# Earlier bias load, other banks for the dispatch and another order of the expert rounds in a vision tower layer

**Profiler page.** The page is one execution under the profiler, slowest core; times in us unless marked ns, Lnnn a source line. Parts: engine busy times, 40 slices in busy tenths (PEclk is TensorE's granted clock), DMA queues, the critical chain, the costliest instruction groups (busy, mean ns, idle before and its releaser), DMA issues.

```text
span 254.6 us, 8017 instructions
## 1 busy us (share of the span) xinstructions
PE 236.4 (93%) x3352; PEld 206.0 (81%) x3352; DVE 174.0 (68%) x395; ACT 120.7 (47%) x237; POOL 58.1 (23%) x66
## 2 busy tenths in 40 slices
PE   7899889999999999999999999979876979889995
PEld 7899679998888998888799889858665879876662
DVE  3646725787857777966788785797975366666773
ACT  5553644355451455634245546174576244553331
POOL 8802401223611112540113361153200000000000
PEclk9999999999999999999999999999999799999999
DMA  6933968830049822015900595754996000002222
GB/s 200 355 49 90 314 186 155 233 130 3 0 102 186 198 100 82 4 23 153 158 1 3 214 399 138 170 80 109 215 214 129 5 3 5 3 3 82 85 82 86
DMA packets 36153, 30.20 MB, mean 119 GB/s; under 512 B 21542, under 2 KB 32022, under 8 KB 36118
## 3 DMA queue, kind: packets, MB, share of 16 engines
q1 hardware_dynamic: 32822, 28.90, 44.4%
q10 hardware_dynamic: 3296, 0.79, 1.6%
HBM read 23.28 MB, written 4.35 MB: 109 GB/s over the span
## 4 chain that ended last, share of the span: by engine, by line
PE 73%; SPq 9%; DVE 6%; DMA 4%; issue 4%; ACT 1%; POOL 0%; DVEq 0%
PE bank L386 23%; PE bank L376 19%; PE bank L723 6%; SPq L321 5%; PE bank L485 5%; PE bank L467 4%; PE bank L704 4%; PE bank L752 4%; DMA f_bias_sb<-L_ffn_bias 4%; PE bank L651 3%; PE bank L499 2%; SPq L274 1%; PE bank L521 1%; PE bank L526 1%; PE bank L523 1%
## 5 line engine op out<-in xcount | busy, mean ns | idle before, releaser
L1371 POOL TENSOR_TENSOR score<-score,row_max 128x512 f32<-128x512 f32 x16 | 16.8, 1049 | 70.7 <-DVE row_max L1073 70.7
L1019 DVE TENSOR_TENSOR xT_low<-bank,xT_high 128x512 fp32r<-128x512 f32 x32 | 20.6, 686 | 17.2 <-ACT xT_high L794 17.0
L794 ACT CAST xT_high<-bank 128x512 fp32r<-128x512 f32 x32 | 17.4, 595 | 18.7 <-PE bank L376 18.7
L815 ACT COPY h<-bank 128x256 f32<-128x256 f32 x16 | 6.0, 373 | 25.0 <-DVE stat L1029 25.0
L376 PE MATMUL bank<-ident,x_sb 128*128 128x128 f32 x128 | 17.0, 275 | 0.5 <-ACT f_biasT L790 0.4
L1330 DVE COPY mixed<-bank 128x512 f32<-128x512 f32 x16 | 11.1, 692 | 8.4 <-PE bank L376 8.4
L790 ACT COPY mixed<-bank 128x512 f32<-128x512 f32 x16 | 9.4, 586 | 15.4 <-PE bank L376 15.4
L376 PE MATMUL bank<-ident,interT_a 128*128 128x128 f32 x64 | 15.6, 285 | 0.9 <-DVE interT_b L772 0.9
L467 PE MATMUL bank<-k_bd,q_eo 128*32 128x128 f32 x512 | 15.6, 274 | 0.0
L376 PEld LDWEIGHTS bank<-ident,x_sb 128*128 128x128 f32 x128 | 14.1, 141 | 1.8 <-issue 1.6
L723 PE MATMUL bank<-inner_bd,f_sb 64*128 64x128 f32 x256 | 15.1, 274 | 0.0
(11 more groups left out here) (159 smaller groups left out, 591.7 us busy)
## 6 DMA issues: line engine op xcount, KB each, us to landing
x_sb<-x SPq DMA_DIRECT2D x16, 512.0 KB, 5.7
f_sb<-L_ffn_f SPq DMA_DIRECT2D x32, 128.0 KB, 4.4
v_bd<-v_scratch SPq DMA_DIRECT2D x16, 136.0 KB, 4.3
v_scratch<-v_sb SPq DMA_DIRECT2D x8, 256.0 KB, 2.2
f_early<-L_ffn_f SPq DMA_DIRECT2D x4, 512.0 KB, 5.4
out<-y_sb SPq DMA_DIRECT2D x16, 128.0 KB, 1.7
k_bd<-kT SPq DMA_DIRECT2D x14, 128.0 KB, 2.6
v_bd<-v_scratch SPq DMA_DIRECT2D x14, 120.0 KB, 3.1
```

The source lines that it names most:

```text
L794: nc.scalar.copy(dst, bank[i][:, :]).then_inc(high_done[i] if done is None else done, 1)
L1019: nc.vector.tensor_tensor(dst, bank[i][:, :], high_part.bitcast(F32), ALU.subtract).then_inc(copied[i], 1)
L1371: nc.gpsimd.tensor_tensor(rows, rows, row_max[:, t, :].unsqueeze(2).broadcast_to([P, 16, KEYS]), ALU.subtract).then_inc(shifted, 1)
```

**Old kernel.**

| | before |
|---|---|
| time, median of 3 | 256.41 us (254.56 to 258.27) |
| profiled execution | 256.52 us, span 254.6 us |
| TensorE busy | 236.4 us, 93% |
| VectorE busy | 174.0 us, 68% |
| ScalarE busy | 120.7 us, 47% |
| mean granted clock of TensorE | 0.993 |

**Reference program.**

```python
h = einsum('bhid,oi,od->bho', x, weighted_sum, weight)
h = h + attn(layernorm(h))              # 13 neighbours, softmax, projection
g = layernorm(h).reshape(B, 16, 32, 256)
logits = einsum('bgtd,des->bgtes', g, controller) + tie
perm = (logits == max(logits, axis=-3)) # one token of 32 for each expert
dispatched = einsum('bgtd,bgtes->bgesd', g, perm)
inner = relu(einsum('bgesd,desf->bgesf', dispatched, f1) + bias)
intermediate = einsum('bgesf,esfd->bgesd', inner, f2)
h = h + einsum('bgesd,bgtes->bgtd', intermediate, perm)
```

**Patch.**

- The four loads of the expert bias are issued before the controller weights; TensorE turns the bias ahead of the qkv weights, and VectorE instead of ScalarE copies it out.
- Of the x tiles of batch 1 only the first is issued before `spread_kv(0)`; the other three are issued in it, behind the spread keys.
- The last routing adds the ties into the SBUF tensor `score` instead of in place in its bank, and takes maximum and pick from there; the pick has a semaphore of its own. Its turned pick goes to bank 0 instead of bank 2.
- From dispatch 2 on, the dispatches use the sets (0, 1, 4, 5), (6, 7, 3, 2), (1, 4, 5, 6), (7, 3, 2, 0) and the last two again. The pick of batch 3 is turned before dispatch 4 instead of before dispatch 5. From dispatch 3 on VectorE copies rows 0 and 1 and ScalarE rows 2 and 3.
- `expand(1)`, `expand(2)` and `expand(3)` each run between the two `contract` calls of the round before.

```diff
-        ROUTE2, PERM2, ROUTE3, PERM3 = (3, L3), (3, L3 + 1), (2, L2 + 2), (2, L2 + 3)
+        ROUTE2, PERM2, ROUTE3, PERM3 = (3, L3), (3, L3 + 1), (2, L2 + 2), (0, XN_TURN[0] + 2)
...
-        ROW_BANKS = ((4, 5, 6, 7), (4, 5, 6, 7), (0, 1, 4, 5), (6, 7, 3, 0), (1, 4, 5, 6), (7, 3, 0, 1), (4, 5, 6, 2), (7, 3, 0, 1))
+        ROW_BANKS = ((4, 5, 6, 7), (4, 5, 6, 7), (0, 1, 4, 5), (6, 7, 3, 2), (1, 4, 5, 6), (7, 3, 2, 0), (1, 4, 5, 6), (7, 3, 2, 0))
...
                 for g in range(2 if first else 4):
                     sp.dma_start(k_bd[32 * g:32 * g + 32, :, g, PAD:PAD + SEQ], kT[32 * g:32 * g + 32, :, :]).then_inc(k_spread, 16)
-                if not first:
+                if first:
+                    load_x(1, X0[1], range(1, TILES))
+                else:
...
+            for q4 in range(4):
+                sp.dma_start(f_bias_sb[q4:SLOTS:4, :].rearrange("g (j f) -> g j f", j=2),
+                             f_bias.rearrange("e s f -> (e s f)").rearrange("(g j q f) -> q g j f", j=2, q=4, g=8)[q4]).then_inc(f_bias_loaded, 16)
             sp.dma_start(ctl_sb[:, :, :], controller.rearrange("(k p) e s -> p k (e s)", p=P)).then_inc(ctl_loaded, 16)
...
-            load_x(1, X0[1])
-            for q4 in range(4):
-                sp.dma_start(f_bias_sb[q4:SLOTS:4, :].rearrange("g (j f) -> g j f", j=2),
-                             f_bias.rearrange("e s f -> (e s f)").rearrange("(g j q f) -> q g j f", j=2, q=4, g=8)[q4]).then_inc(f_bias_loaded, 16)
+            load_x(1, X0[1], (0,))
             spread_kv(0, WIDE0, 4, True)
...
+            pe.wait_ge(f_bias_loaded, 64)
+            turn4(0, X0[0] + 4, [f_bias_sb[0:32, :]])
             for n in (1, 0, 2):
                 turn_qkv_weights(n)
...
-            pe.wait_ge(f_bias_loaded, 64)
-            turn4(0, X0[0] + 5, [f_bias_sb[0:32, :]])
             turn_x(1, 0, after(PREP, jobs_in(0)[0]))
...
             dispatch(2)
             dispatch(3)
-            dispatch(4)
             turn_perms(3, *PERM3)
-            dispatch(5)
-            dispatch(6)
-            dispatch(7)
+            for i in range(4, 8):
+                dispatch(i)
...
             expand(0)
-            expand(1)
             for rnd in range(4):
                 contract(0, rnd)
+                if rnd < 3:
+                    expand(rnd + 1)
                 contract(1, rnd)
-                if rnd < 2:
-                    expand(rnd + 2)
...
-            take_dispatched(act, nc.scalar.copy, 3, (0, 1, 3))
-            take_dispatched(act, nc.scalar.copy, 4, (1, 3))
             keep_perms(3, *PERM3)
-            take_dispatched(act, nc.scalar.copy, 5, (0, 2))
-            take_dispatched(act, nc.scalar.copy, 6, (1, 3))
-            take_dispatched(act, nc.scalar.copy, 7, (1, 3))
+            for i in range(3, 8):
+                take_dispatched(act, nc.scalar.copy, i, (2, 3))
...
             odd_experts(0)
-            odd_experts(1)
             for n in range(16):
                 take_contracted(act, nc.scalar.copy, n, 0)
-                if n in (3, 7):
-                    odd_experts(n // 4 + 2)
+                if n in (1, 5, 9):
+                    odd_experts(n // 4 + 1)
...
-            route_ties(*ROUTE3)
-            route_max(3, ROUTE3[0])
-            route_pick(3, ROUTE3[0])
+            k, job = ROUTE3
+            logits = flat(score[:, 0, :, :]).rearrange("p (g t) -> p g t", t=GROUP)
+            dve.wait_ge(filled[k], job + 1)
+            nc.vector.tensor_tensor(logits, by_group(k), tie[:, :].unsqueeze(1).broadcast_to([P, SEQ // GROUP, GROUP]),
+                                    ALU.add).then_inc(copied[k], 1)
...
-            take_dispatched(dve, nc.vector.tensor_copy, 3, (2,))
-            take_dispatched(dve, nc.vector.tensor_copy, 4, (0, 2))
-            take_dispatched(dve, nc.vector.tensor_copy, 5, (1, 3))
-            take_dispatched(dve, nc.vector.tensor_copy, 6, (0, 2))
-            take_dispatched(dve, nc.vector.tensor_copy, 7, (0, 2))
+            for i in range(3, 8):
+                take_dispatched(dve, nc.vector.tensor_copy, i, (0, 1))
```

More of the change, by code:

```diff
@@ L49 @@
 X0 = (0, 0)
+XN0 = (5, 4)
 WIDE0 = 2
@@ L202, in build @@
         xn2_ready = sem("xn2_ready")
-        tied, gmax_done = sem("tied"), sem("gmax_done")
+        tied, gmax_done, last_picked = sem("tied"), sem("gmax_done"), sem("last_picked")
         f1_loaded = [sem(f"f1_loaded{i}") for i in range(4)]
@@ L235, in last_proj @@
             return (1, PREP[1] + L01 + 2 + t // 2) if t % 2 else (4, LW + 2 + t // 2)
-        ROW_BANKS = ((4, 5, 6, 7), (4, 5, 6, 7), (0, 1, 4, 5), (6, 7, 3, 0), (1, 4, 5, 6), (7, 3, 0, 1), (4, 5, 6, 2), (7, 3, 0, 1))
-        ROW_JOB0 = (XN_TURN[0] + 1, XN_TURN[1] + 1, L2 + 4, L3 + 2, LW + 4, LW + 2, LW, LW)
+        ROW_BANKS = ((4, 5, 6, 7), (4, 5, 6, 7), (0, 1, 4, 5), (6, 7, 3, 2), (1, 4, 5, 6), (7, 3, 2, 0), (1, 4, 5, 6), (7, 3, 2, 0))
+        ROW_JOB0 = (XN_TURN[0] + 1, XN_TURN[1] + 1, L2 + 3, L3 + 2, LW + 4, LW + 2, LW, LW)
         def row_tile(i, c):
             k = ROW_BANKS[i][c]
-            return k, ROW_JOB0[k] + sum(k in banks for banks in ROW_BANKS[:i])
+            return k, ROW_JOB0[k] + sum(k in banks for banks in ROW_BANKS[:i]) + (1 if k == PERM3[0] and i > 2 else 0)
         def perm_rows(b):
@@ L252, in f1_part @@
             return f1_early[:, rnd, k, :, :] if rnd < 2 else f1_late[:, n, :, :] if n < 3 else f1_last
-        ROW_END = [ROW_JOB0[k] + sum(k in banks for banks in ROW_BANKS) for k in range(8)]
+        ROW_END = [ROW_JOB0[k] + sum(k in banks for banks in ROW_BANKS) + (1 if k == PERM3[0] else 0) for k in range(8)]
         MIX0 = [n + (2 if k in (4, 5) else 0) for k, n in enumerate(ROW_END)]
@@ L269, in _, with load_x @@
         def _(sp):
-            def load_x(b, waits):
-                for t in range(TILES):
+            def load_x(b, waits, tiles=range(TILES)):
+                for t in tiles:
                     if waits is not None:
@@ L507, in turn_perms @@
                     pe.wait_ge(copied[2], jobs_in(b)[1] + 9)
-                else:
-                    k, routed = (ROUTE2, ROUTE3)[b - 2]
-                    pe.wait_ge(copied[k], routed + 1)
+                elif b == 2:
+                    pe.wait_ge(copied[ROUTE2[0]], ROUTE2[1] + 1)
+                else:
+                    pe.wait_ge(last_picked, 1)
                 turn4(i, job, [permT[:, t * P:(t + 1) * P] for t in range(4 * b, 4 * b + 4)])
@@ L575, in _ @@
                     if t == 0:
-                        room(i, X0[i] + 4)
+                        room(i, XN0[i])
                     last = nc.tensor.transpose(bank[i][:, t * P:(t + 1) * P], xn[:, t, i * P:(i + 1) * P], ident[:, :])
@@ L579, in _ @@
                         last.then_inc(filled[i], 1)
-            wide_first(2, HIGH0[0] + 5, after(X0, 5), WIDE0)
+            wide_first(2, HIGH0[0] + 5, after(XN0, 1), WIDE0)
             for r in (3, 0, 1):
@@ L905, in _ @@
             for i in range(2):
-                high(i, X0[i] + 4, xnT_high[:, i, :])
+                high(i, XN0[i], xnT_high[:, i, :])
             qkv_high(2)
@@ L920, in _ @@
             queries(1, WIDE0)
-            take(0, X0[0] + 5, f_biasT[:, :], bank[0][:, 0:32])
             for b in range(3):
@@ L1173, in _ @@
             nc.vector.tensor_tensor(var_eps[:, 3:4], mean_var[:, 3:4, 1], var_eps[:, 3:4], ALU.add).then_inc(eps_added, 1)
+            dve.wait_ge(filled[0], X0[0] + 5)
+            nc.vector.tensor_copy(f_biasT[:, :], bank[0][:, 0:32]).then_inc(copied[0], 1)
             normalise_first(3, rstd_ready)
@@ L1300, in _ @@
             take_dispatched(dve, nc.vector.tensor_copy, 1, (3,))
-            route_ties(*ROUTE3)
-            route_max(3, ROUTE3[0])
-            route_pick(3, ROUTE3[0])
-            take_dispatched(dve, nc.vector.tensor_copy, 2, (3,))
-            take_dispatched(dve, nc.vector.tensor_copy, 3, (2,))
-            take_dispatched(dve, nc.vector.tensor_copy, 4, (0, 2))
-            take_dispatched(dve, nc.vector.tensor_copy, 5, (1, 3))
-            take_dispatched(dve, nc.vector.tensor_copy, 6, (0, 2))
-            take_dispatched(dve, nc.vector.tensor_copy, 7, (0, 2))
+            k, job = ROUTE3
[3 more added lines that the diff above has]
+                                    ALU.add).then_inc(copied[k], 1)
+            dve.wait_ge(copied[k], job + 1)
+            nc.vector.tensor_reduce(gmax[:, :], logits, AX.X, ALU.max).then_inc(gmax_done, 1)
+            dve.wait_ge(gmax_done, BATCH)
+            nc.vector.tensor_tensor(permT[:, SEQ * 3:SEQ * 4].rearrange("p (g t) -> p g t", t=GROUP), logits,
+                                    gmax[:, :].unsqueeze(2).broadcast_to([P, SEQ // GROUP, GROUP]), ALU.is_equal).then_inc(last_picked, 1)
+            take_dispatched(dve, nc.vector.tensor_copy, 2, (3,))
+            for i in range(3, 8):
+                take_dispatched(dve, nc.vector.tensor_copy, i, (0, 1))
             def even_experts(rnd):
@@ L1319, in _ @@
             even_experts(0)
```

(5 more changed lines are left out.)

**After the run.** The edit cost 0.59% of the run time.

| | before | after |
|---|---|---|
| time, median of 20 | 256.14 us | 257.52 us (256.24 to 259.70) |
| ratio | 1 | 1.0059 (95% interval 1.0037 to 1.0081) |
| profiled execution | span 254.6 us | 257.02 us, span 255.2 us |
| TensorE busy | 236.4 us | 238.2 us |
| mean granted clock | 0.993 | 0.984 |

The kernel became slower by 1.4 us; the prediction was 252.3 us. The two profiled spans differ by only 0.6 us: the profiled execution of the kernel before took 0.4 us more than its median, that of the kernel after 0.5 us less. The clock differs as well: over its 20 runs the changed kernel has a median granted clock of 0.984 and never one above 0.993, while in 29 runs of the kernel before, taken beside the experiments, the median is 0.993 and 12 have 0.999 or 1.000.

The account below looks back on a forecast made before the run. TensorE, busy for 93% of the span, was taken as the bound. Minus 1.2, minus 2.6, minus 0.8 and plus 0.4 made minus 4.2 us of 256.41 us: 252.3 us predicted, 8 times in 10 between 250.0 and 255.0 us.

Parts of the forecast that it names:

- The expert bias: Before the x tiles: loads issued before the controller weights end TensorE's 0.76 us wait and 0.37 us for ScalarE's copy; minus 1.2 us.
- The dispatch: 186.50 to 198.20 us: dispatch 3 starts at once, then two VectorE copies, about 1.3 us, set the pace; minus 2.6 us.
- part of the 1.41 us kept: In the dispatch: some of TensorE's unexplained 1.41 us wait stays within the worked-out end near 195.4 us.
- The clock behind it: First expert round, before at a granted clock of 0.50: a denser dispatch may hold the clock; minus 0.8 us.
- The order of the rounds: Second product after the first expert round: waits for addition and ReLU, replacing earlier idle time; plus 0.4 us.
- The exchange of waits: Behind the first expert round: about 1.8 us for addition and ReLU replaces 1.53 us of idle TensorE.
- The way to the other side: Dispatch and expert rounds: both stalls stay, 1.8 us wait added, later rounds stall 0.5 us each, clock falls; near 257 us.

**Why the prediction was wrong.**

The kernel became slower by 0.59% (256.14 to 257.52 us), where minus 4.2 us had been forecast. **The main cause is the new order of the expert rounds.** Put alone into the kernel before it cost 2.5 us (ratio 1.0097, interval 1.0057 to 1.0136); taken alone out of the changed kernel it turned the loss of 0.59% into a gain of 0.49% (ratio 0.9951, interval 0.9921 to 0.9982). Against the forecast two terms failed by more than 2 us each, that order and the dispatch. (The terms add up to 252.2 us; the forecast was given as 252.3 us.) The four terms of the sum, one by one:

- **The expert bias, forecast minus 1.2 us: right.** TensorE turned the next x tile at 36.28 us instead of 37.67 us, and 1.24 us of it were still there at dispatch 2. Over all traces the gain at that x tile is 0.8 to 1.5 us, since the wait of 0.76 us for the bias loads, which the forecast counted, does not stand in each trace with the old place. Changes to bias and dispatch together ran 1.3 us faster than the kernel before (ratio 0.9951), and the dispatch part alone 0.15 us, within its uncertainty, which leaves about 1.1 us for the bias. The bias part was not run alone.
- **The dispatch, forecast minus 2.6 us: this term failed.** The mechanism inside the dispatch came as told: dispatches follow each other 1.4 us apart and the last begins 1.0 us earlier in the kernel with that part alone. But 24 products into dispatch 7 TensorE stops, for nothing that the profile shows, and this stop does not have a length, it has an end: 197.39 us before and 197.46 us with the dispatch part alone, so that the stop grew from 1.41 to 2.51 us. Measured gain: 0.15 us at a ratio of 0.9994 (0.9961 to 1.0027). What sets the end is the loads of the second expert weights (f2), which keep the DMA engines full (a share of about 1.1) until about 194.7 us before and 193.3 us after; the end comes some 2.6 us later in both. With 2 MB of these 4 MB left out the stop vanished. The prediction had written "part of the 1.41 us kept", as if the stop were a fixed cost. Its pace was right: without the stop dispatch 7 would have ended at about 195.2 us (it began at 194.00 us, and a whole dispatch takes 1.17 us), where 195.4 us had been worked out; with it, it ended at 198.0 us.
- **The clock behind it, forecast minus 0.8 us: nothing.** With a stop of 2.22 us the granted clock still fell to 0.50 and the first expert round took 3.5 us, where its products take 2.1 us at 1.00. Holding the clock would have brought next to nothing here, which the forecast had left out. In the kernel with the order alone, and in one that gave TensorE other work during the wait for the ReLU, it stayed at 1.00 through this round, and TensorE stopped for 1.22 and 0.95 us at 117 products instead: from the end of the stop in dispatch 7 to the product behind that place it took 4.15 and 3.98 us at a clock of 1.00, and 4.03 us in the kernel before at 0.50.
- **The order of the rounds, forecast plus 0.4 us, measured plus 2.5 us: this term failed.** The exchange of waits was told right: a wait of 1.76 us for addition and ReLU came (1.8 us forecast), and the 1.53 us of idle TensorE in round 1 went. Two things were left out. The first is the clock. Behind the new wait it fell to 0.50, and the next 32 second products took 3.27 us (3.46 us with the order alone) instead of 1.92 us, about 1.4 us more. With TensorE kept turning the identity through the same wait they took 2.06 us at a clock of 1.00; with the order alone and with half of f2 left out the clock had stood at 1.00 through dispatch 7 and the first round and fell only behind this wait. So the bare wait brings the fall, and not what went before it. What the fall costs is smaller: from these products to the last stage that trace takes 0.4 us less, because short stops come up in the later rounds. That kernel was at 1.0010 instead of 1.0059, 1.3 us better; most of this is not the clock but an earlier dispatch (0.3 us) and the end (0.8 us). The second is the end: in the profiles of the changed kernel, of the order alone, of the changed kernel with half of f2 and of the one with only round 1 put back, the last store lands in 2.5 to 2.7 us instead of 1.7 us, and a 16 KB transfer of instructions goes just ahead of it; in the kernel before, in the two others with the old order and in the one with the filled wait the transfer is earlier and the store takes 1.7 us. With the order alone wait, clock and stall make 1.8 us and the end 1.0 us, 2.8 us against 2.5 us measured. With expert round 1 alone put back ahead of the second products, so that TensorE does not wait for the ReLU, the kernel was at 0.9999 (0.9971 to 1.0026) instead of 1.0059: about 1.5 us of the loss hang on what follows the first round. The end is read from one profile of each kernel. Whether the order shifts that transfer by moving program blocks or by moving time was not tried.

Sum of the parts: minus 1.2, minus 0.15, plus 2.5, or about plus 1.2 us, against 1.4 us between the medians. The way to the other side that the prediction named, 257 us by both stalls staying, the wait on top and the clock falling as before, is close to the time that was measured, in part by luck: one of the two stalls went, the later rounds show no stalls of 0.5 us in the changed kernel, the clock fell once more, and the late last store was not in it.

Why such a stop in mid-stream: the breaks stand at fixed places of TensorE's program. Seven of the eight traces have one 24 products into dispatch 7 (all but that with half of f2), and six have the next 117 products into round 0, so 8 + 117 pairs of weight load and product, about 250 instructions, lie between them; and the page of the profile counts 27 instruction transfers with 0.44 MB together, 16 KB each. The DMA views show one such transfer 2.2 to 3.2 us ahead of the end of each of the 18 stops between dispatch 7 and the end of round 1. The one ahead of the stop in dispatch 7 goes at 194.5 us before and at 193.0 us after, with the last of the f2 loads, and at 190.5 us with half of f2. So the stops are read as TensorE waiting for its next block of instructions, whose transfer is held up behind the f2 loads. The view does not say which engine a transfer is for, so this last link is argued and not shown. The Trainium skill, page "Runtime: NRT & Kernel Launch", section "Instruction fetch mechanics", has the same block: the sequencer refills in blocks of 16 KB, or 256 instructions, by a DMA queue of its own. It calls the cost of crossing a boundary mostly hidden; by the reading above the traces differ here, with stops of 1.4 to 2.8 us behind the f2 loads and of up to 2.1 us without them.

On the clock the Trainium skill, page "TensorE: Matmul & The Clock Gate", section "HAM oscillation — how this bites in real kernels", says that waits between bursts of matmuls bring the clock back to half, and that the next burst then starts slow. The trace agrees for the new wait: behind its 1.76 us the next 32 products ran at 0.50. It does not agree for each wait: behind stops of 1.40 and 1.69 us in dispatch 7, with the order alone and with the filled wait, the clock stayed at 1.00.

**What to carry to other kernels.**

A stall that no engine explains may have a fixed end rather than a fixed length: before counting a gain ahead of it, ask what ends it, and look whether the DMA engines are full until shortly before. When two phases of matmuls are reordered, see what TensorE does between the producer and its first consumer: the independent phase that stood there hid two vector operations, and a bare wait can be followed by a lower clock. Do not count what the clock costs in one phase as a gain of the whole: here holding it saved 1.2 us in the 32 products and 0.4 us up to the last stage, since something else, by all signs the supply of instructions, then set the pace.

**What was not expected of the hardware.**

- Small products seem to outrun the supply of instructions even with idle DMA: in the kernel with half of f2 loaded, TensorE stopped for 1.50 us in round 0 while the DMA share was under 0.1. In five traces the next block of about 250 instructions began 4.0 to 4.2 us after the stop in dispatch 7, whether the clock was 0.50 or 1.00.
- The same stop does not always lower the clock. Behind 1.41 us in dispatch 7 it fell at once in the kernel before, with the dispatch part alone it fell only about 2 us later, and behind 1.40 us with the order alone and 1.69 us with the wait filled it did not fall; behind 1.53 us in round 1 it stayed at 1.00, and behind the 1.76 us for the ReLU it fell in all three profiles that have this wait bare.
- A store near an instruction transfer lands later: after up to 3.6 us in mid-stream and 2.5 to 2.7 us as the last store, instead of 1.7 us. In mid-stream nothing was seen to wait for it; on the last store its 0.8 to 1.0 us are added to the span.
- The changed kernel's median is 1.4 us above that of before, yet up to the start of the last stage its profile is 0.14 us ahead (225.86 against 226.00 us). That pair of profiles shows only 0.6 us of the loss.
